# A four-layer transformer kernel on one core: the prologue, key norms, switch's end and down projections placed elsewhere, and score products over all 128 rows

**Trace summary.** How to read it: one execution, slowest core, us unless ns; L and a number is a source line. 1 busy time by engine, 2 the same in 40 slices (tenths; PEclk the granted TensorE clock), 3 DMA queues, 4 the chain that set the end, 5 groups by cost and what they waited for, 6 DMA issues and landing times.

```text
span 2551.9 us, 47029 instructions
## 1 busy us (share of the span) xinstructions
PE 2299.0 (90%) x16894; PEld 1428.0 (56%) x16894; DVE 1829.3 (72%) x4390; ACT 1196.7 (47%) x2562; POOL 785.0 (31%) x793
## 2 busy tenths in 40 slices
PE   2889998899999999999999888898888999999898
PEld 0355665666655555555555444565565666666666
DVE  0567777777676777777777666888888877676675
ACT  2475666554333333333333334555666555555453
POOL 3111111103456566565656563211111111111000
PEclk9899999999999999999999999999999999999999
DMA  2452222220011010110111033232223332222210
GB/s 71 117 153 56 62 67 66 67 53 34 6 41 46 21 46 21 46 42 25 54 39 41 21 86 116 70 103 73 68 69 82 84 91 58 73 77 76 56 37 3
DMA packets 55476, 154.08 MB, mean 60 GB/s; under 512 B 12700, under 2 KB 17764, under 8 KB 52684
## 3 DMA queue, kind: packets, MB, share of 16 engines
q1 hardware_dynamic: 55244, 151.06, 20.8%
HBM read 123.76 MB, written 27.06 MB: 59 GB/s over the span
## 4 chain that ended last, share of the span: by engine, by line
PE 67%; DVE 16%; issue 7%; ACT 5%; POOL 3%; DMA 2%; SPq 1%; DVEq 0%; ACTq 0%; POOLq 0%
PE bank L935 9%; PE bank L984 8%; PE bank L889 7%; PE bank L963 7%; DVE mxp L1661 6%; PE bank L942 5%; PE bank L787 4%; PE bank L778 4%; PE bank L821 4%; PE bank L887 3%; PE bank L677 2%; PE bank L650 2%; PE bank L940 2%; PE bank L972 2%; PE bank L665 1%
## 5 line engine op out<-in xcount | busy, mean ns | idle before, releaser
L1218 ACT ACTIVATE P<-bank 128x400 f32<-128x400 f32 x1272 | 627.0, 505 | 813.5 <-PE bank L942 615.3
L1661 DVE TENSOR_REDUCE mxp<-bank 100x1 f32<-100x482 f32 x1152 | 746.4, 655 | 302.1 <-PE bank L889 159.8
L889 PE MATMUL bank<-KS,qreg 97*128 97x482 bf16 x1152 | 439.9, 382 | 80.5 <-DVE mxp L1661 51.7
L616 POOL TENSOR_TENSOR accP<-accP,P 128x400 f32<-128x400 f32 x352 | 366.5, 1041 | 363.6 <-ACT P L1206 262.8
L942 PE MATMUL bank<-qreg,KS 99*128 99x200 bf16 x2304 | 399.3, 255 | 3.3 <-ACT P L1218 1.8
L1206 ACT ACTIVATE P<-P 128x400 f32<-128x400 f32 x264 | 141.5, 536 | 440.6 <-DVE P L1686 429.0
L1657 DVE CUSTOM_DVE_ANT_0 early<-bank,early 100x482 f32<-100x482 f32 x384 | 247.2, 656 | 108.3 <-PE bank L889 101.5
L984 PE MATMUL bank<-P,vreg 128*128 128x400 f32 x768 | 314.2, 505 | 1.5 <-ACT P L1206 1.2
L942 PEld LDWEIGHTS bank<-qreg,KS 99*128 99x128 bf16 x2304 | 220.2, 102 | 168.3 <-issue 44.7
L963 PE MATMUL bank<-P,vreg 128*32 128x300 f32 (+1 forms) x4608 | 280.8, 353 | 3.3
L520 POOL TENSOR_TENSOR rstd_S<-rstd_S,half_power 100x1 f32<-100x1 f32 x32 | 17.6, 551 | 689.5 <-DVE rstd_S L1293 689.4
(11 more groups left out here) (236 smaller groups left out, 3483.0 us busy)
## 6 DMA issues: line engine op xcount, KB each, us to landing
KS<-scratch_k SPq DMA_DIRECT2D x288, 90.4 KB
KS<-scratch_odd SPq DMA_DIRECT2D x288, 90.4 KB
ctxT<-in_ctxT SPq DMA_DIRECT2D x31, 768.0 KB, 4.6
scratch_k<-kpreg SPq DMA_DIRECT2D x12, 1084.5 KB, 5.0
scratch_odd<-kpreg SPq DMA_DIRECT2D x12, 1084.5 KB, 5.0
switch_w<-in_swq SPq DMA_DIRECT2D x8, 1280.0 KB, 5.5
switch_w<-in_swv SPq DMA_DIRECT2D x8, 1280.0 KB, 5.5
vreg<-in_ctxN SPq DMA_DIRECT2D x8, 768.0 KB, 4.2
```

Source lines behind the costliest of these rows:

```text
L616: pool.tensor_tensor(dst, dst, src, ALU.add).then_inc(*did("p_added", s, g, c))
L889: mm = pe.matmul(dst, qreg[0:BIAS_ROW + 1, t % 2, own], KS[0:BIAS_ROW + 1, h // 2, cols], start=True, stop=True)
L1218: act.activation(P[0:CW, n, :], bank[c % 2][0:CW, 0:GW], ACT.Exp).then_inc(*did("exp", s, g, c))
L1661: V_.reduce_max(mxp[:, GH * g + i, ch:ch + 1], src, AX).then_inc(*did("max_chunk", t, n))
```

**Old kernel.**

| | before |
|---|---|
| median of 3 runs | 2567.36 us |
| the profiled execution's own time | 2553.71 us |
| its span | 2551.9 us |
| mean granted TensorE clock | 0.973 |
| PE busy | 2299.0 us (90%) |
| PE weight loads | 1428.0 us (56%) |
| DVE busy | 1829.3 us (72%) |
| ACT busy | 1196.7 us (47%) |
| POOL busy | 785.0 us (31%) |
| PE's share of the chain that ended last | 67% |

**Reference program.**

```python
# x: [8, 100, 128], ctx_1024: [8, 1444, 128], all float32
x = x + _L0_xattn_ref(_layernorm(x), ctx_1024, mask, Wq, bq, Wkv, bkv, gq, gk, Wo, bo)   # 16 heads of 8
...
q = rms_norm(q, gq)
k = rms_norm(k, gk)
scores = jnp.einsum('bhnd,bhmd->bhnm', q, k) * scale
attn = jax.nn.softmax(scores + bias, axis=-1)
out = jnp.einsum('bhnm,bhmd->bhnd', attn, v)
...
x = x + _L0_ffn_ref(_layernorm(x), gate_w, w13, w2)        # 8 experts, top 2 of grouped
x = x + _L1_xattn_ref(_layernorm(x), ctx_1024, Wq, Wk, Wv, Wo)   # 16 heads of 64, no bias
x = x + _L1_ffn_ref(_layernorm(x), Wq, Wkv, Ws, Wd, Wo)    # switch attention
x = x + _L2_xattn_ref(...)                                 # 16 heads of 8, no norm of q and k
x = x + _L2_ffn_ref(...)                                   # 16 experts of 64, top 4
x = x + _L3_xattn_ref(..., mask per query, ...)            # 16 heads of 8
x = x + _L3_ffn_ref(...)                                   # 8 experts of 192, top 2
return x
```

**Modification.**

- Prologue: PE and ACT no longer wait for all of GpSimd's memsets (`pool_setup`) and all constants; `ident` and `headsum` have a semaphore of their own (`first_in`). Slot 0's `prepare` and `values_in` begin one slot earlier. The first two elements' keys alternate banks 6 and 7. Layer 0's expert weights are loaded from step 8, no longer from step -48.
- Norms: for later elements of layer 0 the three key-norm products and what follows them stand two steps later; value projections change steps and banks.
- Switch's end: the last transposes and the output product stand five steps later, in a lane of their own, the product in bank 7.
- Layer 3's down projections are emitted in pairs of banks, all 128-row products first and then the 64-row ones.
- `LIFTED` has 19 steps in place of 15, partly other ones.
- The small layers' score products read all 128 rows of `KS` and `QS` in place of 99. In the 29 further rows `KS` holds ones and `QS` zeros.

```diff
...
 def key_steps(t):
-    return KEYS_AT.get(t, (0, 0, (1, 4, 7)))[2]
+    return (1, 2, 4) if t < 2 else KEYS_AT.get(t, (0, 0, (1, 4, 7)))[2]
+def key_banks(t):
+    return (6, 7, 6) if t < 2 else (6, 6, 6)
+def norm_steps(t):
+    return (14, 14, 16) if t < 2 else (15, 17, 19)
+def side_at(t):
+    return STEPS * (t - 1) if t else -2 * STEPS
...
 def value_steps(t):
-    return (24, 25, 26, 27) if t in (2 * B, 2 * B + 1) else (16, 18, 19, 20)
+    return (24, 25, 26, 27) if t in (2 * B, 2 * B + 1) else (12, 16, 18, 20)
...
 def value_banks(t):
-    return (6, 7, 6, 7) if t in (2 * B, 2 * B + 1) else (7, 7, 6, 7)
+    return (6, 7, 6, 7) if t in (2 * B, 2 * B + 1) else (6, 7, 7, 7)
...
        3: ((24, 6), (27, 7), (29, 6), (32, 7), (37, 6), (37, 7))}
-DOWNS = {0: ((39, 6), (50, 7)), 2: ((36, 6), (39, 7), (43, 6), (44, 7)), 3: ((43, 6), (44, 7), (46, 6), (48, 7))}
+DOWNS = {0: ((39, 6), (50, 7)), 2: ((36, 6), (39, 7), (43, 6), (44, 7)), 3: ((43, 6), (43, 7), (46, 6), (46, 7))}
...
-LIFTED = (0, 1, 2, 30, 31, 32, 33, 40, 41, 42, 43, 44, 45, 46, 47)
+LIFTED = (0, 1, 2, 3, 7, 17, 18, 19, 20, 21, 31, 40, 41, 42, 43, 44, 45, 46, 47)
...
                         sp.wait_ge(*seen("mrow_ready"))
+                        sp.wait_ge(*seen("pool_setup"))
...
             def out_at(t):
-                return key_lane(t) + (37 if layer(t) == 0 else 21)
+                return key_lane(t) + (39 if layer(t) == 0 else 21)
...
             def weights():
-                yield -STEPS
+                yield 8
...
                 yield STEPS
+                sp.dma_start(lift[PAD_ROW:PAD_ROW + 1, 1, :], a["padrow"][:, SP_ - CW:SP_]).then_inc(*did("lift_in", by=16))
...
             load("bk", 0, "weights_in0")
-            for t, n in ((ident, "ident"), (headsum, "headsum"), (gqk, "gqk"), (own_dims, "own_dims")):
-                sp.dma_start(t[...], a[n]).then_inc(*did("const_in", by=16))
+            for t, n in ((ident, "ident"), (headsum, "headsum")):
+                sp.dma_start(t[...], a[n]).then_inc(*did("first_in", by=16))
...
                 load(n, 0, "weights_in0")
+            for t, n in ((gqk, "gqk"), (own_dims, "own_dims"), (picks, "picks"), (before, "before"), (earlier, "earlier")):
+                sp.dma_start(t[...], a[n]).then_inc(*did("const_in", by=16))
             context(1)
-            for t, n in ((picks, "picks"), (before, "before"), (earlier, "earlier")):
-                sp.dma_start(t[...], a[n]).then_inc(*did("const_in", by=16))
-            sp.wait_ge(*seen("pool_setup"))
-            sp.dma_start(lift[PAD_ROW:PAD_ROW + 1, 1, :], a["padrow"][:, SP_ - CW:SP_]).then_inc(*did("const_in", by=16))
...
         def _(pool):
-            for ap, value in ((ones[:, :], 1.0), (half_power[:, :], -0.5), (KS[:, :, KN:], 0.0), (KS[STACK:ROWS, :, :], 1.0),
+            for ap, value in ((ones[:, :], 1.0), (half_power[:, :], -0.5), (KS[:, :, KN:], 0.0), (KS[STACK:, :, :], 1.0),
                               (lift[:, :, :], 0.0), (lifts[:, :, :], 0.0), (lift[STACK:STACK + 1, :, :], 1.0), (lifts[PAD_ROW:PAD_ROW + 1, :, :], 1.0),
-                              (qreg[:, :, H * T:], 0.0), (qreg[STACK:ROWS, :, :], 1.0),
+                              (qreg[:, :, H * T:], 0.0), (qreg[STACK:, :, :], 0.0), (qreg[STACK:ROWS, :, :], 1.0),
...
                     cols = slice(ch * CH, (ch + 1) * CH)
-                    yield (21 if l == 0 else 6) + 2 * ch
+                    yield (23 if l == 0 else 6) + 2 * ch
...
                     cols = slice(ch * CH, (ch + 1) * CH)
-                    yield (28 if l == 0 else 14) + 2 * ch
+                    yield (30 if l == 0 else 14) + 2 * ch
...
                 pool.wait_ge(*seen("max_scores", t - 2, STEPS - 1))
+                pool.memset(qreg[STACK:, t % 2, :], 0.0).then_inc(*did("q_ones", t))
+                pool.wait_ge(*so_far("q_ones"))
...
             side = Weave(lane((STEPS * (p + 1), ffn(p)) for p in range(SLOTS)),
-                         lane((STEPS * (t - 1), prepare(t)) for t in range(SLOTS)),
+                         lane((side_at(t), prepare(t)) for t in range(SLOTS)),
...
         def _(pe):
-            pe.wait_ge(*seen("pool_setup"))
-            pe.wait_ge(*seen("const_in"))
+            pe.wait_ge(*seen("first_in"))
...
                     yield key_steps(t)[ch]
-                    ps = unit(6, "k", t, ch)
+                    ps = unit(key_banks(t)[ch], "k", t, ch)
...
                     for ch in range(NCH):
-                        yield 13 + 2 * ch
-                        ps = unit(6, "k_rms", t, ch)
+                        yield norm_steps(t)[ch]
+                        ps = unit(key_banks(t)[ch], "k_rms", t, ch)
...
                         mm.then_inc(*filled("up", p, i))
-                    else:
+                    elif l == 3 and i % 2 == 0:
+                        ps = [unit(DOWNS[l][i + s][1], "down", p, i + s) for s in (0, 1)]
+                        pe.wait_ge(*seen("hidden", p, downs[i][0]))
+                        for rows in (128, 64):
+                            for n in (0, 1):
+                                for s in (0, 1):
+                                    for q, (m, r, size) in enumerate(downs[i + s][1][n][1]):
+                                        if size == rows:
+                                            mm = pe.matmul(ps[s][0:T, n * D:(n + 1) * D],
+                                                           hm[r:r + rows, (m // 2) % HM, (m % 2) * T:(m % 2 + 1) * T],
+                                                           w["w2", l][r:r + rows, m, :], start=(n == 0 and q == 0),
+                                                           stop=(q == 1), skip_group_check=True)
+                                    if n == 1 and rows == 64:
+                                        mm.then_inc(*filled("down", p, i + s))
+                    elif l != 3:
...
                 mm.then_inc(*filled("self_out", p))
-                yield 53
+            def switch_out(p):
+                yield 58
...
                 mm.then_inc(*filled("zT", p))
-                yield 55
-                ps = unit(6, "y1", p)
+                yield 60
+                ps = unit(7, "y1", p)
...
                 if n == 0:
+                    if t == 0:
+                        pe.wait_ge(*seen("pool_setup"))
+                        pe.wait_ge(*seen("const_in"))
...
                 lifted = l == 1 and not on_vector(s, t)
+                if (s, t) == (B, LIFTED[0]):
+                    pe.wait_ge(*seen("lift_in"))
...
                     for n in (0, 1):
-                        mm = pe.matmul(ps[0:CW, 2 * T * n:2 * T * (n + 1)], KS[0:ROWS, 2 * g + n, cols],
-                                       QS[s % 2][0:ROWS, 2 * g + n, :], start=(l != 3), stop=(l != 3 or n == 1))
+                        mm = pe.matmul(ps[0:CW, 2 * T * n:2 * T * (n + 1)], KS[:, 2 * g + n, cols],
+                                       QS[s % 2][:, 2 * g + n, :], start=(l != 3), stop=(l != 3 or n == 1))
...
                          lane((STEPS * (p + 1), experts(p)) for p in range(SLOTS) if layer(p) != 1),
-                         lane((STEPS * (t - 1), prepare(t)) for t in range(SLOTS)),
+                         lane((STEPS * (p + 1), switch_out(p)) for p in range(B, 2 * B)),
+                         lane((side_at(t), prepare(t)) for t in range(SLOTS)),
                          lane((key_lane(t), keys(t)) for t in KEYED),
-                         lane((STEPS * (t - 1), values_in(t)) for t in KEYED))
+                         lane((side_at(t), values_in(t)) for t in KEYED))
...
         def _(act):
-            act.wait_ge(*seen("pool_setup"))
...
                         cols = slice(ch * CH, (ch + 1) * CH)
-                        yield 20 + 2 * ch
+                        yield 22 + 2 * ch
...
                     cols = slice(ch * CH, (ch + 1) * CH)
-                    yield (27 if l == 0 else 13) + 2 * ch
+                    yield (29 if l == 0 else 13) + 2 * ch
...
                                    ).then_inc(*emptied("pT", p, n))
-                yield 54
+            def switch_out(p):
+                yield 59
...
                          lane((STEPS * (p + 1), experts(p)) for p in range(SLOTS) if layer(p) != 1),
-                         lane((STEPS * (t - 1), prepare(t)) for t in range(SLOTS)),
+                         lane((STEPS * (p + 1), switch_out(p)) for p in range(B, 2 * B)),
+                         lane((side_at(t), prepare(t)) for t in range(SLOTS)),
                          lane((key_lane(t), keys(t)) for t in KEYED),
-                         lane((STEPS * (t - 1), values_in(t)) for t in KEYED))
+                         lane((side_at(t), values_in(t)) for t in KEYED))
...
             V_ = nc.vector
+            V_.memset(eps6[:, :], 1e-6).then_inc(*did("setup"))
+            dve.wait_ge(*seen("first_in"))
+            V_.tensor_copy(identb[:, :], ident[:, :]).then_inc(*did("setup"))
```

(27 more changed lines are left out.)

**Predicted.** It took a serial start, then PE's pace, as the bound. Start 28, norms 4 and 3 us more, with half of the rest given back, made 35 us saved: 2532 us, range 2500 to 2558 us.

**Outcome.** Run time went down by 2.8%.

The changed kernel takes 2490.65 us (median of 4 runs, 2484.36 to 2497.60) against 2562.99 us before (4 runs, 2551.17 to 2575.83): a ratio of 0.9717, 95% interval 0.9661 to 0.9774.

What follows compares the result with a forecast made beforehand.

Steps and rivals of the forecast that it cites:

- the moved end of the switch: Switch's end, moved later: about 3 us saved at best, by shortening waits that other work partly fills.
- the other choice of lifted steps: Four more lifted steps in eight slots: added PE work equals the waiting for DVE it saves, nothing net.
- 32 PE products of about 0.17 us, 5 us: Cost on PE of four more lifted steps in eight slots, expected to save as much waiting for DVE.
- The down projections: Layer 3's paired down projections: about 3 us saved at best, by shortening waits that other work partly fills.
- The start: Prologue up to the first maxima: PE begins near 9 us, first maxima near 59 us, 28 us saved.
- Slot 0's value products: Prologue: values and queries made earlier take 4.09 us of products and about 2 us around them off the path: 6 us.
- the alternating banks: Keys and norms of two elements: PE fills one bank while ACT drains the other, about 8 us saved.
- The norms' 4 us: PE's 16.2 us of waits for the key norm, 130 to 640 us, partly go with two steps more distance.
- Rows cost no time: Score products over all 128 rows: 371 ns a product against 382 ns over 97, so no added time.
- none gained: Score products over all 128 rows: no time expected to be saved.
- The way feared to the other side: Fuller products or moved side jobs slow PE's steady score products 5%: over 40 us lost, ending near 2575 us.

**Why the prediction was wrong.**

**The main cause was counted as nothing.** The prediction gave the moved end of the switch about 3 us and the other choice of lifted steps (the steps at which PE adds the shift in place of DVE) nothing net. Together they are the largest part of the gain: with both undone every slot of layer 1 went back from 110.4 to 115.1 us, 31 us over the layer in the traces, and the kernel took 2528.44 us, a ratio to before of 0.9878 in place of 0.9717. Before, DVE ran two 1.53 us reductions almost back to back and then waited 2.60 us in order for GpSimd's last partial sum, and the maxima and subtractions behind it let PE run dry. The prediction said that other work partly fills such waits, as PE sets the pace. It did not: PE was busy 770.4 of 818.6 us of layer 1 (slots 9 to 15), and 48.2 us were idle; after the change 23.9 us of 788.4 are idle. The waits listed for PE there by name were small (10.7 us for maxima in three slots, 892 to 1238 us); a 3.04 us piece of "issue" in the chain at 934.57 us stands at the same place. About half of the gain is elsewhere in the slot: with the 15 old lifted steps put back alone a slot took 112.6 us, as the switch's own products, at steps 21 and 22, waited again for DVE's and ACT's copies. "32 PE products of about 0.17 us, 5 us" was sized right: three slots ran 12 more of them and their group grew from 15.0 to 18.9 us. What they save was sized far too low: 2.2 us a slot net.

**The down projections were mis-sized.** They were given 3 us at best, as shorter waits. With them one bank at a time again the kernel took 2514.03 us, ratio 0.9817, some 26 us more, and 13.9 us more in the stretch of the traces that holds five of the eight.
```profile
L787 PE MATMUL bank<-switch_w,hm 128*100 128x128 f32 (+1 forms) x256 | 50.0, 303 | 0.3 <-DVE hm L1539 0.3
L787 PE MATMUL bank<-qt_odd,hm 64*100 64x128 f32 x256 | 35.6, 279 | 0.0
L787 PE MATMUL bank<-early,hm 128*100 128x128 f32 x256 | 31.4, 277 | 0.0
```

The Trainium skill, in "TensorEngine Tiling (Array Packing)", section "Key Properties", says that changing the tiling mode drains TensorE. The trace agrees, if a product over 64 rows is such a change: behind each change of height both records of a product start 0.19 to 0.20 us apart in place of 0.11, about 0.18 us a change.

**The start gave 18.2 of the 28 us forecast.** PE began at 12.49 us, not 9: the copy of the identity that it waits for took 5.83 us, while GpSimd's memset of KS ran, and 0.23 us in the kernel before, where it came after the memsets. The copy ended less than 0.1 us after the memset did (1.92 us plus 10.35 us in the chain). The Trainium skill, "SBUF — State Buffer", section "SBUF: two separate sides", says that a VectorE operation in a 2-port mode and a GpSimd operation take a shared port pair in turn, each for its whole instruction; the trace agrees, if the copy runs in such a mode, which no row names. Then PE stood 5.43 us for slot 0's norm, which the change had moved ahead of the key norm. Its power runs on GpSimd behind the memsets, at 23.68 us. The changed kernel's timeline (start, duration, engine, line, with idle time before and its releaser in brackets) has both waits:

```profile
6.50 5.83 DVE L1312 CAST identb<-ident 128x128 bf16<-128x128 f32 x1 [5.64 <-DMA headsum<-in_headsum]
...
12.30 1.14 DVE L1316 TENSOR_SCALAR qt_odd<-qt_odd 8x1536 bf16<-8x1536 uint8 x1
12.31 0.32 POOL L531 MEMSET lift<- 128x256 bf16 x1
12.49 0.66 PE L1047 MATMUL bank<-ident,headsum 128*32 128x128 f32 x6 [12.49 <-DVE identb L1312]
...
24.76 0.40 PE L700 MATMUL bank<-ident,xn_S 100*128 100x100 f32 x1 [5.43 <-DVE xn_S L1336]
```

Slot 0's value products did not leave the path either, as the prediction had it for 6 us: DVE had the last keys at 36.7 us, and ACT began their copy only at 42.94, behind the value products' own copies. These three are larger together than the 9.8 us missing; what the alternating banks gave against them was not measured apart.

**The norms' 4 us were lost to the clock.** PE's waits for the key norm fell by more than the 4 us forecast, from 16.2 to 9.9 us: the five waits at the second activation are gone, and five shorter ones at the first value product, which the change had moved to step 12 in the bank of the norm's sums, took their place. But slots 0 to 7 took 4.6 us more. Behind two of the five new waits the granted clock fell to 0.50 for 27.3 us, at 216 and 417 us, in slots 2 and 5; these took 74.2 us each where they took 67.9 and 67.8 before. The other six slots took 8.1 us less together. The same two falls, within 6 us of the same times, stand in the traces of all four kernels that keep the changed kernel's layer 0 and undo only later parts, so they belong to the change and are no chance of one execution. The prediction has no term for the clock. No run isolates the norms or the value products' new bank.

**"Rows cost no time" held, "none gained" is open.** A product over 128 rows took 254 ns, one over 99 rows 255. But with 99 rows put back in the changed kernel it took 2503.14 us, ratio 0.9781 for 0.9717, with a lower clock in all four runs, while 128 rows in the kernel before gave a ratio of 1.0000. The 99 rows changed which of the waits in layer 0 the clock fell behind, five of five in place of three; whether by the rows' own work or by the shifted times is not shown.

**What adds up.** In the two traces, 56.5 us apart, the start gives 18.2 us, layer 1 30.4 and layer 3 17.7; layer 0, layer 2 and the last slot take back 9.9. Undoing layer 1's two parts gives back 31 us in its slots and undoing the down projections 13.9 us in layer 3's, so these two name most of both gains. The medians differ by 72 us, as the changed kernel's profiled execution is its longest and the one before was near its shortest. The ratios give larger sizes (41 us for layer 1's parts, 26 for the down projections, 16 for the rows), each with an interval of about half a point, 13 us, to either side, and are not to be added; layer 1's size is the one that rests on equal steps in the traces. The way feared to the other side, a PE slowed in its steady stretch by 5%, did not come: the maxima products took 440.9 us for 439.9.

**What to carry to other kernels.**

Where engines run in program order, look a nearly busy engine's slot over step by step: a small loss that comes back in every slot (here 4.7 us in 115) was worth more than the start (30.4 us for 18.2). A wait of a feeding engine for a third one belongs behind that engine's work for the bottleneck, not ahead of it. Divide a group's busy time by its count and compare it with like groups: products of mixed row heights at 0.20 us a record where uniform ones take 0.12 ask for sorting by height. Before a side job changes its bank, look at who frees that bank: a 2 us wait of PE can be followed by a stretch at half the clock that costs three times as much (6.3 us in slot 2).

**What the runs showed of the hardware.**

Alternating f32 products over 128 and 64 rows cost PE 0.20 us a record, and 0.12 us when sorted by height with the two 64-row halves side by side (50.1 and 29.8 us for 256 records). 64-row records on rows 0 to 63 and on rows 64 to 127, into two banks, start 6 to 7 ns apart.

A DVE copy of 128x128 to bf16 took 5.83 us beside a GpSimd memset and 0.23 us without one. In the same prologue GpSimd's memset of `lifts` took 1.46 us beside a DVE operation of 1.14 us, and 0.77 us without one.

In layer 0 of the changed kernel PE waited 1.98 us up to 214.37 us, the granted clock fell at 215.9 us and stayed at 0.50 for 27.3 us, though PE was busy 26.05 of them.

A granted clock of 1.00 at the start of a trace is not to be trusted. Two records of products of 482 columns (chain rows, first before, then after) took the same:

```profile
28.73 1.99 PE bank L650 x2
```

```profile
55.99 1.99 PE bank L666 x2
```

The first stands in a stretch shown at 1.00 (the kernel before, ahead of its first clock record at 84.1 us), the second in one recorded at 0.50, 1.2 GHz. The kernel before did its prologue at 1.2 GHz too, so its mean of 0.973 flatters it against 0.960: with the time ahead of the first record (84.1 and 17.9 us) counted at 0.50, both traces come to 0.956 (an estimate).
